# First quantised feed-forward: input rounding, and the normalising of each pair's second tile, on GpSimd

**Trace summary.** How to read it: one execution, slowest core, us unless ns; L and a number is a source line. 1 busy time by engine, 2 the same in 40 slices (tenths; PEclk the granted TensorE clock), 3 DMA queues, 4 the chain that set the end, 5 groups by cost and what they waited for, 6 DMA issues and landing times.

```text
span 1055.2 us, 29185 instructions
## 1 busy us (share of the span) xinstructions
PE 904.0 (86%) x9556; PEld 561.1 (53%) x9556; DVE 736.6 (70%) x2016; ACT 684.2 (65%) x1499; POOL 470.3 (45%) x1015
## 2 busy tenths in 40 slices
PE   4889988995668856589999998989999899999998
PEld 3744444442336624344455454689854445554798
DVE  4567777774898879977888887454537766667444
ACT  3556556654876657676777764556767677775565
POOL 6422257663205533430123447566641259888300
PEclk9999889997666956889999999999999999999999
DMA  6977568645779997000000000578820001110011
GB/s 189 161 90 100 42 80 90 97 56 127 200 90 178 176 179 117 1 1 2 2 2 13 11 15 23 161 192 254 250 63 22 2 3 42 42 43 22 12 35 35
DMA packets 300443, 84.95 MB, mean 81 GB/s; under 512 B 211929, under 2 KB 287097, under 8 KB 300314
## 3 DMA queue, kind: packets, MB, share of 16 engines
q1 hardware_dynamic: 293962, 67.11, 38.3%
q0 software_dynamic: 5488, 15.88, 4.6%
q10 hardware_dynamic: 864, 0.27, 0.1%
HBM read 50.70 MB, written 35.51 MB: 82 GB/s over the span
## 4 chain that ended last, share of the span: by engine, by line
PE 63%; DVE 21%; issue 8%; POOL 4%; ACT 3%; DMA 1%; SPq 0%; DVEq 0%; ACTq 0%; POOLq 0%
PE bank L1361 16%; DVE nmax L1865 8%; PE bank L1393 7%; PE bank L1706 4%; PE bank L1692 4%; PE bank L1491 3%; PE bank L1375 3%; PE bank L1739 3%; PE bank L1747 3%; PE bank L1364 2%; DVE small L2078 2%; PE bank L1500 2%; PE bank L1351 2%; DVE stats L1786 1%; PE bank L1518 1%
## 5 line engine op out<-in xcount | busy, mean ns | idle before, releaser
L1865 DVE TENSOR_REDUCE nmax<-bank 128x8 f32<-128x1024 f32 x192 | 234.7, 1222 | 126.3 <-PE bank L1364 125.2
L1023 ACT ACTIVATE probs_space<-bank 128x1024 f32<-128x1024 f32 x192 | 196.5, 1023 | 155.5 <-PE bank L1375 154.5
L1361 PE MATMUL bank<-q_one,k_all 32*128 32x512 f32 x768 | 218.8, 638 | 32.6 <-DVE nmax L1865 27.4
L1364 PE MATMUL bank<-k_one,q_all 32*128 32x512 f32 x768 | 218.0, 642 | 1.8 <-DVE nmax L1865 0.9
L1393 PEld LDWEIGHTS bank<-probs_space,vals 128*32 128x32 f32 x3072 | 73.5, 110 | 124.4 <-issue 123.8
L1393 PE MATMUL bank<-probs_space,vals 128*32 128x128 f32 x3072 | 126.3, 283 | 0.0
L1361 PEld LDWEIGHTS bank<-q_one,k_all 32*128 32x128 f32 x768 | 62.2, 185 | 62.1 <-issue 58.2
L653 POOL TENSOR_TENSOR var_b<-stats 128x8 f32<-128x8 f32 (+3 forms) x32 | 6.8, 213 | 172.5 <-DVE stats L1786 171.2
L1033 ACT ACTIVATE k_one<-k_all,one_head 128x512 f32<-128x512 f32 x96 | 68.9, 722 | 20.8 <-DVE k_all L1889 19.3
L752 POOL CAST nmax_parts<-nmax 128x16 bf16<-128x16 f32 x64 | 12.6, 196 | 152.5 <-DVE nmax L1865 138.1
L1375 PE MATMUL bank<-nmax_one,ones_bf 12*128 12x512 bf16 x384 | 79.1, 384 | 0.0
(11 more groups left out here) (340 smaller groups left out, 2240.3 us busy)
## 6 DMA issues: line engine op xcount, KB each, us to landing
expert_rows<-zeros SPq DMA_DIRECT2D x8, 2322.0 KB, 35.3
context<-expert_w SPq DMA_DIRECT2D x31, 322.0 KB
k_one<-expert_w SPq DMA_DIRECT2D x15, 322.0 KB
late<-_L_ffn_down_weights_dram POOLq DMA_DIRECT2D x9, 512.0 KB, 5.0
late<-in_L_ffn_up_weights_dram POOLq DMA_DIRECT2D x9, 512.0 KB, 4.0
q_one<-expert_rows SPq DMA_DIRECT2D x46, 64.5 KB
q_scratch<-late SPq DMA_DIRECT2D x8, 256.0 KB
v_scratch<-moe_w SPq DMA_DIRECT2D x8, 256.0 KB
```

The source lines that it names most:

```text
L1023: act.activation(probs[:, 2 * g:2 * g + 2, :, :].rearrange("k g i q -> k (g i q)"), bank_pair[1][:, :, :].rearrange("k g f -> k (g f)"), A ...
L1361: pe.matmul(bank[2 + s], group(k_all, u, 2 * g + s), group(q_one, u, 2 * g + s), start=not masked, stop=False)
L1364: m = pe.matmul(bank[s], group(q_all, v, 2 * f + s), group(k_one, v, 2 * f + s), start=not masked, stop=True)
L1865: dve.tensor_reduce(nmax[:, u % 2, 0, :].rearrange("q (g i) -> q g i", i=HG)[:, 2 * g:2 * g + 2, :], bank_pair[0][:, :, :].rearrange("q g ...
```

**Timings so far.**

- time, median of 3 runs: 1052.41 us (1051.12 to 1055.67)
- the profiled execution's own time: 1056.96 us, span 1055.2 us
- busy, share of the span: PE 86%, VectorE 70%, ScalarE 65%, GpSimd 45%
- chain that ended last: PE 63%, DVE 21%, issue 8%, POOL 4%, ACT 3%
- F0's stretch, 255 to 318 us of the span (63 us), busy: VectorE 55.70, ScalarE 47.82, PE 40.28, GpSimd 8.12 us
- mean granted TensorE clock in that stretch: 0.66 of full speed

**Computes.**

```python
def _L0_ffn_ref(x, w1, w2):          # w1: 512x128, w2: 128x512
    def _quant_act(x):
        scale = 127.0 / jnp.clip(jnp.max(jnp.abs(x), axis=-1, keepdims=True), EPS, None)
        xq = jnp.clip(jnp.round(x * scale), -128.0, 127.0) / scale
        return x + jax.lax.stop_gradient(xq - x)
    def _bitlinear(x, w):
        return jnp.einsum('bsi,oi->bso', _quant_act(x), _quant_weight(w))
    h = jax.nn.gelu(_bitlinear(x, w1), approximate=False)
    return _bitlinear(h, w2)

x = x + tanh(g_xattn[0]) * _L0_xattn_ref(_layernorm(x), ctx_1024, ...)
x = x + tanh(g_ffn[0])   * _L0_ffn_ref(_layernorm(x), L0_ffn_w1, L0_ffn_w2)
x = x + tanh(g_xattn[1]) * _L1_xattn_ref(_layernorm(x), ctx_1024, ctx_1024, mask)
x = x + tanh(g_ffn[1])   * _L1_ffn_ref(_layernorm(x), w_gate, w_up, w_down)   # gated, quantised too (F1)
```

**Modification.** GpSimd rounds the pairs of F0 as it does those of F1 (one function for both layers now) and normalises the second tile of each pair; ScalarE normalises only the first. VectorE no longer rounds the input, and waits for both tiles (`bit_xn` and the new `bit_xp`). GpSimd's order in F0 is: round pair u, then (at two steps) a group of norms, then the second tile of pair u + 1. The norms of the attention's last eight tiles stand in step j = -2, ahead of the second tile of the fourth pair; those of the next attention's first eight tiles in step j = 3, behind the second tile of the ninth pair.

```diff
--- before.py
+++ after.py
@@ -826,11 +826,21 @@
                     butterfly_steps(3, STAGES)
                 if 0 <= v - QUANTISED_FROM < 15:
                     quantised_weight(*divmod(v - QUANTISED_FROM, 3))
-            for first, last in ((0, 8), (8, 24), (24, NT)):
-                norms(NT, first, last)
-            def rounded_F1(stats_before):
-
-                pairs, steps = bit_pairs("F1"), NP + 2
+            norms(NT, 0, 8)
+            norms(NT, 8, 24)
+            def rounded(layer, stats_before):
+
+                pairs = bit_pairs(layer)
+                steps = 0 if layer == "F0" else NP + 2
+
+                def second_of_pair(u):
+                    n = 2 * u + 1
+                    past(pool, "bit_qx", pairs + u - 1)
+                    pool.wait_ge(S("norms"), NORMS[layer] + n + 1)
+                    pool.tensor_scalar(xn_quad[:, n % 4, :], tile_of(x, n), rstd[:, n:n + 1], shift[:, n:n + 1],
+                                       ALU.mult, ALU.add).then_inc(S("bit_xp"), 1)
+                if layer == "F0":
+                    second_of_pair(0)
                 for j in range(-4, NP):
                     u, v = j + 4, j + 2
                     inv = small[:, j % 2, 8:12]
@@ -843,6 +853,16 @@
                             m = pool.tensor_scalar(xq[:, n, :], xn_quad[:, n, :], inv[:, r:r + 1], TO_HALF, ALU.mult,
                                                    ALU.add)
                         m.then_inc(S("bit_qx"), 1)
+                    if layer == "F0":
+                        if j == -2:
+                            norms(stats_before - NT, 24, NT)
+                        if live(u + 1, NP):
+                            second_of_pair(u + 1)
+                        if j == 3:
+                            norms(stats_before, 0, 8)
+                        elif j == 11:
+                            norms(stats_before, 8, 24)
+                        continue
                     if j == 6:
                         pool.wait_ge(S("keep_in"), 16)
                         wait(pool, "L1_pv", NT)
@@ -853,10 +873,10 @@
                                          .broadcast_to([NT, HG, HG, HR])).then_inc(S("mask_f"), 1)
                     if j >= 3 and j % 4 == 3 and j < NP - 1:
                         norms(stats_before, 2 * j - 6, 2 * j + 2)
-                norms(stats_before, NT - 8, NT)
-
-            norms(2 * NT, 0, 8)
-            norms(2 * NT, 8, 24)
+                if layer == "F1":
+                    norms(stats_before, NT - 8, NT)
+
+            rounded("F0", 2 * NT)
             for u in range(NT):
                 if 3 <= u < 10:
                     if u == 3:
@@ -869,7 +889,7 @@
                                    ALU.mult, ALU.add).then_inc(S("L1_xn"), 1)
             norms(3 * NT, 8, 24)
             norms(3 * NT, 24, NT)
-            rounded_F1(4 * NT)
+            rounded("F1", 4 * NT)
 
             if "F2" in phases:
                 def norm_of_quad(c):
@@ -1130,7 +1150,7 @@
                     if live(u, NP):
                         past(act, "bit_qx", pairs + u - 1)
                         act.wait_ge(S("norms"), NORMS[layer] + 2 * u + 2)
-                        for n in (2 * u, 2 * u + 1):
+                        for n in (2 * u, 2 * u + 1) if gated else (2 * u,):
                             m = act.activation(xn_quad[:, n % 4, :], tile_of(x, n), ACT.Identity,
                                                bias=shift[:, n:n + 1], scale=rstd[:, n:n + 1])
                         m.then_inc(S("bit_xn"), 1)
@@ -2055,6 +2075,8 @@
                     cols = slice(0 if a else 2, 4 if b else 2)
                     if a:
                         dve.wait_ge(S("bit_xn"), pairs + u + 1)
+                        if not gated:
+                            dve.wait_ge(S("bit_xp"), u + 1)
                         s_top = step(dve.tensor_reduce(top[:, 0:2], xn_quad[:, 2 * (u % 2):2 * (u % 2) + 2, :], AX.X,
                                                        ALU.max, apply_absolute_value=True))
                     if live(j, NP):
@@ -2089,7 +2111,7 @@
                         tile_stats(2 * j + 1)
                     if a or b:
                         dve.wait_ge(S("bit_step"), s_whole)
-                        if a and gated:
+                        if a:
                             past(dve, "bit_qx", pairs + u - 1)
                         s_inv = step(dve.reciprocal(inv[:, cols], whole[:, cols]))
                         m = dve.tensor_tensor(scale[:, cols], ffn_sw[:, cols], whole[:, cols], ALU.mult)
@@ -2097,13 +2119,6 @@
                             m = dve.tensor_scalar(small[:, j % 2, 16:18], whole[:, 0:2], ffn_sw[:, 4:5], None, ALU.mult)
                         m.then_inc(S("bit_inv"), 1)
                         dve.wait_ge(S("bit_step"), s_inv)
-                    if a and not gated:
-                        past(dve, "bit_xt", pairs + u - 1)
-                        for r in range(2):
-                            n = 2 * (u % 2) + r
-                            m = dve.tensor_scalar(xq[:, n, :], xn_quad[:, n, :], inv[:, r:r + 1], TO_HALF, ALU.mult,
-                                                  ALU.add)
-                        m.then_inc(S("bit_qx"), 1)
                     if b:
                         for r in range(2):
                             n = 2 * (v % 2) + r
```

**Effect.** Change in run time: +1.2%.

The changed kernel took 1068.88 us (median of 5 runs, 1064.24 to 1080.44) against 1054.97 us (median of 5, 1051.12 to 1059.47): a ratio of 1.0124, with a 95% interval of 1.008 to 1.0167, or 13 us more (8 to 18). The profiled execution (1080.44 us, mean granted TensorE clock 0.913) was a disturbed one; in F0 it agrees with a second profile of the same kernel (1067.25 us, clock 0.928; a step of 4.40 us in both, F0 89.19 and 88.77 us), and differences behind F0 are taken from that second one. F0's time runs here from its first maximum to the first scores of the next attention.

The account below looks back on a forecast made before the run. VectorE was taken to set the pace in the first quantised feed-forward. A GpSimd link adding 6 us over some eleven steps, a start 4.3 us late and 1 us for norms gave about +11 us: 1063 us, between 1056.5 and 1067.5.

Parts of the forecast that it names:

- The step: First quantised feed-forward: GpSimd's rounding and normalising become a serial link before VectorE's next maximum; 3.82 to 4.4 us.
- the sum: Forecast step in the first quantised feed-forward: 2.64 + 1.19 + 0.44 + 0.1 = 4.4 us.
- The hold-up between VectorE and GpSimd: First quantised feed-forward: two GpSimd roundings take 1.19 us, just while VectorE rounds the hidden tiles.
- their short form: Other side: GpSimd's roundings run short beside VectorE, step near 3.9 us, about 1053 us; within half a per cent 0.14.
- The late start: Fourth pair of the first quantised feed-forward: its maximum waits for the attention's last norms on GpSimd, 4.3 us late.
- Norms between two later steps: First quantised feed-forward: norms put behind the eighth pair's rounding delay the ninth's by another 1 us.
- the tail of the phase and what follows should only shift: End of the first quantised feed-forward and later stages: they only move later, with no further loss counted.
- The sum of 11 us: Whole forecast loss, in the first quantised feed-forward: longer steps 6 us, late start 4.3, later norms 1; about +11 us.
- The range: Forecast bounds for the whole kernel's time: between 1056.5 and 1067.5 us.

Follow-up runs that it names:

- the repeat: The changed kernel run once more with no edit, against the kernel before: 1071.81 us (median of 4) beside 1055.18 us, a ratio of 1.0183 (1.0121 to 1.0246).

**Why the direction and the mechanism were right and the time was missed.**

**The main cause.** The kernel became 13 us slower (8 to 18), and 11.9 us of it lie in the first quantised feed-forward (77.3 to 89.2 us from its first maximum to the next attention's first scores), because its input now passes through one serial chain on GpSimd. Of these 11.9 us, 4.7 are a late start, 5.9 longer steps, 1.1 the norms that GpSimd takes between two steps, and 0.2 the tail. With the second tile normalised one pair earlier, and nothing else changed, 9.5 us of it were gone (88.8 to 79.2 us).

**The step: right.** The prediction held that rounding on GpSimd, normalising there and VectorE's next maximum would form a link of 4.4 us where a step took 3.82. It took 4.40 us, with VectorE idle for 0.76 us in front of each maximum. That the order makes this link was shown in two ways: the same work with the second tile normalised one pair ahead brought the step to a mean of 3.81 us, and the same order in the kernel before, without GpSimd, brought it to 4.07. GpSimd's slower work and its handovers make up the other 0.33 us, and they lengthen no step where the link is broken. That the sum met 4.40 so closely is partly luck: the rounding took 1.12 us and not 1.19, the two handovers 0.19 and not 0.1. The eleven steps lost 5.3 us without their norms and not 6, since before they averaged 3.92 us (three of them took 4.18, with an idle time of 0.28); the step from the fourth to the fifth pair, which was not counted, lost another 0.6.

**The hold-up between VectorE and GpSimd: rightly sized.** The sum took 1.19 us for a pair of roundings from the gated feed-forward, and not their short form; here it was 1.13 us beside VectorE's rounding of the hidden tiles, and 0.73 where VectorE was idle. VectorE's pair of hidden roundings rose from 0.88 to 1.00 us. With 0.73 the step would be an estimated 4.0 us (4.40 less 0.40), still no gain. The Trainium skill, page "SBUF — State Buffer", section "Who interferes with whom", says that GpSimd's one pair of ports is VectorE's second pair, and that when VectorE's instruction runs in a two-port mode, whichever comes second is blocked for the whole instruction of the other. The trace agrees that both are held up, but not that they exclude each other for the whole of their recorded time: the two pairs were done in 1.24 us from the first start (283.13) to the last end (284.37), where one after the other they would take 0.73 + 0.88 = 1.61.

**The late start: right.** The prediction had 4.3 us for the norms that GpSimd takes ahead of the fourth pair's second tile; the maximum came 4.7 us later. With these norms moved behind the sixth pair's second tile, the maximum came with no wait and the feed-forward took 3.6 us less. With this late start put into the kernel before, by holding the fourth pair's normalising until the norms were out, all of it (4.7 us) stayed to the end of the feed-forward.

**Norms between two later steps: right.** For a second group of norms, which GpSimd takes behind the eighth pair's rounding, the prediction put 1 us; that step took 5.54 us and its neighbours 4.40, which is 1.14.

**The step that failed: "the tail of the phase and what follows should only shift".** The prediction put nothing on what follows the feed-forward. The tail did only shift (0.2 us). What follows did not: in the second profile of the changed kernel, the stages behind the feed-forward took 3.8 us more than before, 3.3 of them in one place, the stretch of the last attention ahead of the last feed-forward's first result, where the granted clock was 0.83 and 0.66 in two windows of 10 us that stood at 1.00 before. A second such place lies at the end of the third attention: in the first profile of the changed kernel the clock there was 0.50 for 20 us and 0.58 for 10, which cost 12 us with the expert slots behind it. With the second tile normalised one pair ahead, where the first feed-forward had lost only 1.9 us, the same 12 us were lost in the same place, and the whole kernel lost 11 (7 to 15 us). With the fourth pair's normalising held back, in the kernel before, until the attention's last norms were out, and no work moved, the first feed-forward lost 4.7 us and the whole kernel 9.7 (6.6 to 13.0). So a later end of the feed-forward can come with a loss of more than its own length, by TensorE's clock, hundreds of us further on. It does not always: with ScalarE, in the kernel before, made to wait with each pair's normalising for the rounding of the pair ahead of it, the feed-forward lost 1.4 us and the kernel 1 (-3 to 5); with the rounding alone moved to GpSimd, 4.0 us and 5.0 (1.3 to 8.5). For the changed kernel itself, the first 13 us (8 to 18) cannot be told from 11.9; the repeat, 19 us (13 to 26) with 11.4 in the feed-forward, can.

**A second miss: the base.** The sum of 11 us was put on 1052.41 us, the median of 3 runs. The kernel before later had medians of 1054.97, 1055.18 (25 runs) and 1056.61 us (20 runs). The measured 1068.88 lies 5.5 us over 1052.41 + 11: 2.6 of it are this base, 0.9 the feed-forward (11.9 for 11), and 2.0, by difference, what follows. The range ended at 1067.5, too near for a kernel whose own runs spread from 1049 to 1070 us.

**What stays open.** Which of the later stretches falls to the lower clock, and for how long, is not a matter of the kernel alone: the changed kernel's two profiles took different courses. No run here tells what decides it. The Trainium skill, page "TensorE: Matmul & The Clock Gate", Part 1 on the clock gate, says that the gate follows how busy TensorE has lately been and that its effect varies from run to run of one kernel. The rows agree as far as they go: in the two profiles of the changed kernel TensorE was busy for 7.17 of 10 us in the window in front, and the clock then was 0.87 for 10 us in the one, and in the other 0.50 for 20 us and 0.58 for 10. Whether the length of the first feed-forward makes such a course more likely is not settled by these runs. The kernel before, too, had 5 runs of 45 at 1067 to 1070 us, with a mean granted clock of 0.92.

**What to carry to other kernels.**

Before work is moved to an idle engine, write its new place in the loop as a chain: what it waits for, and what waits for it. GpSimd, which was 13% busy in the stretch that was changed (8.1 of 63 us), became the one that everything waited for, because its work stood between one step's scales and the next step's first operation; producing one buffer ahead, which a ring of two pairs allowed, took most of the loss in this stage away (9.5 of 11.4 us), though not in the whole time, which stayed 11 us over before. And look at what else stands in that engine's queue: a wait for something late (here the norms of an earlier stage) holds back everything behind it, needed or not.

**What the runs showed of the hardware that was not expected.**

The granted clock at the ends of two attentions, where TensorE is not fully busy (7.9 of 10 us at the third, 8.3 and 9.3 at the last, in the kernel before), took different courses with the same instructions in the stretch, from kernel to kernel and from one execution of the changed kernel to the next: 1.00 throughout at the last one, or 0.83 and 0.66 in two windows of 10 us, which cost 3.3 us; at the third one 0.83 for 10 us, or 0.50 for 30 us, which cost 9.6 us. Ahead of the first quantised feed-forward single profiles differed by 7.1 us in the same way (0.94 and 1.00 in the stretch from 60 to 180 us). With losses of this size, a change of 2 us in one stage (the second tile normalised one pair ahead, against the kernel before) could be seen in the trace and not in the time.
